# First loads by one queue in order of need, the first quarter multiplied pass by pass, and VectorE's early work in another order

**Profiler page.** The page is one execution under the profiler, slowest core; times in us unless marked ns, Lnnn a source line. Parts: engine busy times, 40 slices in busy tenths (PEclk is TensorE's granted clock), DMA queues, the critical chain, the costliest instruction groups (busy, mean ns, idle before and its releaser), DMA issues. The chain is left out here.

```text
span 1080.9 us, 16397 instructions
## 1 busy us (share of the span) xinstructions
PE 1063.5 (98%) x5577; PEld 868.9 (80%) x5577; DVE 520.8 (48%) x974; ACT 324.2 (30%) x534; POOL 44.2 (4%) x119
## 2 busy tenths in 40 slices
PE   8999999999999999999999999999999999999996
PEld 5777777787888888888888888888888888888885
DVE  5688877542235444513444443134544512465667
ACT  4434445422322222322222223322222322222332
POOL 2101001000000000000000000000000000230000
PEclk9999999999999999999999999999999999999999
DMA  8576553211111101101210110112011100401121
GB/s 302 190 249 193 171 182 115 82 44 39 40 57 53 46 25 47 48 0 43 82 47 24 47 47 24 39 29 81 25 46 47 47 0 0 142 27 44 48 86 56
DMA packets 30122, 78.80 MB, mean 73 GB/s; under 512 B 3151, under 2 KB 13641, under 8 KB 26758
## 3 DMA queue, kind: packets, MB, share of 16 engines
q1 hardware_dynamic: 28102, 67.41, 19.2%
q0 software_dynamic: 1696, 9.90, 2.6%
q10 hardware_dynamic: 288, 1.05, 0.3%
HBM read 60.97 MB, written 17.38 MB: 72 GB/s over the span
## 5 line engine op out<-in xcount | busy, mean ns | idle before, releaser
L73 PE MATMUL sps<-hT_hi,qt_hi 128*128 128x512 f32 (+1 forms) x480 | 178.4, 372 | 0.0
L75 PE MATMUL sps<-hT_hi,qt_lo 128*128 128x512 f32 (+1 forms) x480 | 170.0, 354 | 0.0
L74 PE MATMUL sps<-hT_lo,qt_hi 128*128 128x512 f32 (+1 forms) x480 | 168.9, 352 | 0.0
L73 PE MATMUL wps<-g_hi,pt_hi 128*128 128x512 f32 (+1 forms) x400 | 157.0, 392 | 0.0
L74 PE MATMUL wps<-g_lo,pt_hi 128*128 128x512 f32 (+1 forms) x400 | 156.0, 390 | 0.0
L75 PE MATMUL wps<-g_hi,pt_lo 128*128 128x512 f32 (+1 forms) x400 | 155.9, 390 | 0.0
L1143 DVE TENSOR_TENSOR pt_lo<-tps,pt_hi 128x512 fp32r<-128x512 f32 (+1 forms) x120 | 66.5, 557 | 163.7 <-ACT pt_hi L1029 86.7
L1029 ACT CAST pt_hi<-tps 128x512 fp32r<-128x512 f32 (+1 forms) x120 | 57.3, 481 | 263.0 <-PE tps L891 263.0
L75 PEld LDWEIGHTS sps<-hT_hi,qt_lo 128*128 128x128 f32 x480 | 90.8, 189 | 13.6
L74 PEld LDWEIGHTS sps<-hT_lo,qt_hi 128*128 128x128 f32 x480 | 91.1, 190 | 11.0
L73 PEld LDWEIGHTS sps<-hT_hi,qt_hi 128*128 128x128 f32 x480 | 90.9, 189 | 10.4
(11 more groups left out here) (227 smaller groups left out, 1569.9 us busy)
## 6 DMA issues: line engine op xcount, KB each, us to landing
logs_in<-log_counts SPq DMA_DIRECT2D x40, 625.0 KB, 3.8
log_counts<-log_round SPq DMA_DIRECT2D x40, 157.0 KB, 3.0
raw<-in_Wv SPq DMA_DIRECT2D x4, 1024.0 KB, 5.9
raw<-in_Ws SPq DMA_DIRECT2D x4, 1024.0 KB, 5.9
M_all<-m_out SPq DMA_DIRECT2D x16, 256.0 KB, 4.0
A_all<-o_a SPq DMA_DIRECT2D x16, 256.0 KB, 4.9
a_raw<-A_all POOLq DMA_DIRECT2D x4, 1024.0 KB, 5.2
raw<-in_Wl SPq DMA_DIRECT2D x3, 1024.0 KB, 9.4
```

Source lines behind the costliest of these rows:

```text
L73: nc.tensor.matmul(out, l_hi, r_hi, start=start, stop=False, skip_group_check=True)
L74: nc.tensor.matmul(out, l_hi, r_lo, start=False, stop=False, skip_group_check=True)
L75: return nc.tensor.matmul(out, l_lo, r_hi, start=False, stop=stop, skip_group_check=True)
```

**Timings so far.**

- time, median of 3 runs: 1081.71 us (1081.65 to 1082.0)
- profiled execution: time, span: 1082.6 us, 1080.9 us
- TensorE matmuls, busy: 1063.5 us (98%)
- VectorE, busy: 520.8 us (48%)
- ScalarE, busy: 324.2 us (30%)
- 0 to 9 us: TensorE, VectorE busy: 4.19 us, 1.29 us
- 24 to 29 us: TensorE, VectorE busy: 3.58 us, 4.86 us
- 40 to 50 us: TensorE, VectorE busy; granted clock: 9.04 us, 5.16 us; 0.83

**Reference program.**

```python
h = relu(layernorm(x))
q, k, v = (h @ Wq + bq), (h @ Wk + bk), (h @ Wv + bv)      # 4 heads of 512
alpha = einsum('ehc,ehc->eh', q[dst], k[src]) / sqrt(512)  # one number an edge and head
attn = segment_softmax(alpha, dst)
agg = segment_sum(attn * v[src], dst)                      # 1250 x 2048
x_attn = agg + h @ Wskip + bskip
y = x_attn @ Wlin + blin + x_attn[:, :512]
return x + gamma * layernorm(y) + beta
```

**Change tried.** The first quarter of Wq still comes by ScalarE's queue. All else of the first two matrices goes by SyncE's queue in the order second quarter of Wk, of Wq, third and fourth quarters of Wk, of Wq, then the biases, then the third matrix (Wv), which stood ahead of the biases. VectorE casts the high part of Wq's first quarter, ScalarE that of Wk's. TensorE runs 15 matmuls on zeros; for the first quarter it does the four high-by-high matmuls, then the four of one low part, then the four of the other, each pass behind a wait of its own. The transposition of the window numbers follows the second quarter. On VectorE the identity's addition to Wl and the third low part go behind the flags, and the fourth low part goes ahead of the values `vals` and no longer behind them.

```diff
--- before.py
+++ after.py
@@ -48,7 +48,7 @@
 
 HT_AT = 91456
 
-WARM = 14
+WARM = 15
 SCALE = float(D) ** -0.5
 BIG = 1e30
 COUNT_SCALE = 4.0
@@ -59,6 +59,9 @@
 CH_N = [(0, 512), (512, 1024), (1024, N)]
 
 X_PARTS = [(0, NT // 2), (NT // 2, NT - 1)]
+
+
+PARTS = [(0, 1), (1, 2), (2, KT)]
 
 TG = [(0, 4), (4, 8), (8, NT)]
 
@@ -211,13 +214,13 @@
         dst_in, src_in, bias_in, row_in = sem("dst_in"), sem("src_in"), sem("bias_in"), sem("row_in")
         x_in = [sem(f"x_in{k}") for k in range(len(X_PARTS) + 1)]
         raw_in = [sem(f"raw_in{j}") for j in range(RAWS)]
-        first_in = [[sem(f"first_in{j}{c}") for c in range(2)] for j in range(2)]
+        first_in = [[sem(f"first_in{j}{c}") for c in range(3)] for j in range(2)]
         pad_done, consts, tiny_done, zero_done = sem("pad_done"), sem("consts"), sem("tiny_done"), sem("zero_done")
         step_d, dw_done, gt_done, vals_done, rng_done = (sem("dve_step"), sem("dw_done"), sem("gt_done"),
                                                          sem("vals_done"), sem("rng_done"))
         stats_done, var_done, std_done, norm_done = sem("stats_done"), sem("var_done"), sem("std_done"), sem("norm_done")
         h_done, gt_read = sem("h_done"), sem("gt_read")
-        first_hi, first_lo, w_hi_done, w_lo_done, eye_added = (sem("first_hi"), sem("first_lo"), sem("w_hi_done"),
+        first_hi, first_q, first_lo, w_hi_done, w_lo_done, eye_added = (sem("first_hi"), sem("first_q"), sem("first_lo"), sem("w_hi_done"),
                                                                sem("w_lo_done"), sem("eye_added"))
         bias_ready, picks_ready = sem("bias_ready"), sem("picks_ready")
         m0_done, m0_taken = sem("m0_done"), sem("m0_taken")
@@ -260,13 +263,19 @@
                 rows = dram["L"][r * KW * WIN:(r + 1) * KW * WIN, :].rearrange("(k d) (a c) -> (d a) k c", k=KW, a=BLK)
                 sp.dma_start(rows, logs[r % LOG_SLOTS][:, :, :]).then_inc(logs_stored[r % LOG_SLOTS], 16)
 
-            m, h = LOADS[0]
-            sp.dma_start(raw[0][:, 0, :], io[NAMES[m]][h][:, 0, :]).then_inc(first_in[0][0], 16)
+            def load_part(n, k):
+                m, h = LOADS[n]
+                a, b = PARTS[k]
+                sp.dma_start(raw[n][:, a:b, :], io[NAMES[m]][h][:, a:b, :]).then_inc(first_in[n][k], 16)
+
+            load_part(0, 0)
             sp.dma_start(dst_i[:, :], io["dst"]).then_inc(dst_in, 16)
-            sp.dma_start(raw[0][:, 1:KT, :], io[NAMES[m]][h][:, 1:KT, :]).then_inc(first_in[0][1], 16)
-            load(2)
+            for k in (1, 2):
+                for n in range(2):
+                    load_part(n, k)
             for n, name in enumerate(("bq", "bk", "bv", "bs")):
                 sp.dma_start(bias[:, n, :], io[name]).then_inc(bias_in, 16)
+            load(2)
             load(3)
             sp.dma_start(src_i[:, :], io["src"]).then_inc(src_in, 16)
             load(4)
@@ -392,10 +401,9 @@
 
             m, h = LOADS[1]
             act.dma_start(raw[1][:, 0, :], io[NAMES[m]][h][:, 0, :]).then_inc(first_in[1][0], 16)
-            act.dma_start(raw[1][:, 1:KT, :], io[NAMES[m]][h][:, 1:KT, :]).then_inc(first_in[1][1], 16)
             for c in range(KT):
-                for n in range(2):
-                    act.wait_ge(first_in[n][min(c, 1)], 16)
+                for n in range(2 if c else 1):
+                    act.wait_ge(first_in[n][min(c, 2)], 16)
                     nc.scalar.copy(w_hi[n][:, c, :], raw[n][:, c, :]).then_inc(first_hi, 1)
             for n in range(2, HIS):
                 split_hi(n)
@@ -440,7 +448,10 @@
 
             def first_lo_of(c):
                 for n in range(2):
-                    dve.wait_ge(first_hi, 2 * c + n + 1)
+                    if (c, n) == (0, 1):
+                        dve.wait_ge(first_q, 1)
+                    else:
+                        dve.wait_ge(first_hi, 2 * c + n if c else 1)
                     nc.vector.tensor_tensor(w_lo[n][:, c, :], raw[n][:, c, :], w_hi[n][:, c, :].bitcast(F32),
                                             ALU.subtract).then_inc(first_lo, 1)
 
@@ -484,6 +495,8 @@
                 nc.vector.tensor_reduce(bkq4[:, :], bkq[:, :].rearrange("p (h c) -> p h c", h=H), AX_X,
                                         ALU.add).then_inc(picks_ready, 1)
 
+            dve.wait_ge(first_in[1][0], 16)
+            nc.vector.tensor_copy(w_hi[1][:, 0, :], raw[1][:, 0, :]).then_inc(first_q, 1)
             first_lo_of(0)
             dve.wait_ge(dst_in, 16)
             step(nc.vector.tensor_scalar(dw_i[:, :], dst_i[:, :], WIN.bit_length() - 1, None, ALU.arith_shift_right))
@@ -491,8 +504,6 @@
             for c in range(1, KT):
                 first_lo_of(c)
             prepare_biases()
-            add_eye()
-            split_lo(2)
             dve.wait_ge(gt_done, 1)
             for b in range(TB):
                 nc.vector.tensor_reduce(ends[:, b, 0:1], gps[b], AX_X, ALU.min)
@@ -508,13 +519,15 @@
                 last = nc.vector.scalar_tensor_tensor(out=flag[:, b, :], in0=win_i[:, :], scalar=ends[:, b, 1:2],
                                                       in1=flag0[:, b, :], op0=ALU.is_le, op1=ALU.mult)
             step(last)
+            add_eye()
+            split_lo(2)
+            split_lo(3)
             for b in range(TB):
                 nc.vector.tensor_scalar(vals_of[:, b, 0, :], flag[:, b, :], down[:, b:b + 1], None, ALU.mult)
                 last = nc.vector.tensor_scalar(vals_of[:, b, 1, :], flag[:, b, :], up[:, b:b + 1], None, ALU.mult)
             step(last)
             step(nc.vector.tensor_tensor(vals[:, :, :], vals_of[:, 0, :, :], vals_of[:, 1, :, :], ALU.max))
             nc.vector.tensor_tensor(vals[:, :, :], vals[:, :, :], vals_of[:, 2, :, :], ALU.max).then_inc(vals_done, 1)
-            split_lo(3)
             dve.wait_ge(src_in, 16)
             nc.vector.tensor_copy(dstf[:, :], dst_i[:, :])
             step(nc.vector.tensor_copy(srcf[:, :], src_i[:, :]))
@@ -709,13 +722,27 @@
             pe.wait_ge(zero_done, 1)
             for _ in range(WARM):
                 nc.tensor.matmul(wbank[0][:, 0:KW * SB], zero16[:, 0:P], zero16[:, :], start=True, stop=True)
-            for c in range(KT):
+
+            pe.wait_ge(first_hi, 1)
+            pe.wait_ge(first_q, 1)
+            for m in range(KT):
+                nc.tensor.matmul(bps[m][:, :], w_hi[1][:, 0, m * P:(m + 1) * P], w_hi[0][:, 0, :], start=True,
+                                 stop=False, skip_group_check=True)
+            pe.wait_ge(first_lo, 1)
+            for m in range(KT):
+                nc.tensor.matmul(bps[m][:, :], w_hi[1][:, 0, m * P:(m + 1) * P], w_lo[0][:, 0, :], start=False,
+                                 stop=False, skip_group_check=True)
+            pe.wait_ge(first_lo, 2)
+            for m in range(KT):
+                nc.tensor.matmul(bps[m][:, :], w_lo[1][:, 0, m * P:(m + 1) * P], w_hi[0][:, 0, :], start=False,
+                                 stop=False, skip_group_check=True)
+            for c in range(1, KT):
                 pe.wait_ge(first_lo, 2 * c + 2)
                 for m in range(KT):
-                    last = chunk_of(bps[m][:, :], QM, KM, 0, m, c, c == 0, c == KT - 1)
+                    last = chunk_of(bps[m][:, :], QM, KM, 0, m, c, False, c == KT - 1)
                     if c == KT - 1:
                         last.then_inc(m0_done, 1)
-                if c == 0:
+                if c == 1:
                     pe.wait_ge(consts, 1)
                     pe.wait_ge(dw_done, 1)
                     for b in range(TB):
```

**Estimate beforehand.** It took TensorE as the bound (1063.5 of 1080.9 us busy), with the counts bounding the saving at the first window: of 4 us at A only 2.1 remain, 1081.7 - 2.1 = 1079.6 us, range 1077.8 to 1081.2.

**After the run.** About level: a run takes 0.31% less time than it did.

| | before | after |
|---|---|---|
| time, median of 9 runs | 1082.0 us (1081.61 to 1082.99) | 1078.49 us (1078.07 to 1079.81) |
| ratio after / before | | 0.9969, 95% interval 0.9959 to 0.998 |
| span of the profiled execution | 1080.9 us | 1076.7 us |
| TensorE matmuls, busy | 1063.5 us | 1060.2 us |
| VectorE, busy | 520.8 us | 520.6 us |

The kernel became 3.5 us faster (0.31%; by the interval between 2.2 and 4.4 us); 2.1 us were forecast. TensorE has the same matrices to multiply; its idle time (span less busy) falls by 0.9 us and its busy time by 3.3 us, as fewer matmuls ran at half rate. Neither number says what set the time.

What follows compares the result with a forecast made beforehand.

Steps and rivals of the forecast that it cites:

- their terms: VectorE's work before the picks: 1.2 us of subtractions done earlier, the rest landing 0.9 us earlier, taken off together.
- almost 4 us at A: Product behind the first quarter: fourth low part there near 24.4, not 28.21; only 2.1 us remain, TensorE idling at first window.
- The forecast of 2.1 us for the picks: End of the first window's counting on VectorE: ranges from 33.78 to 31.7, picks from 43.02 to 40.9 us.
- its two terms: VectorE ahead of the picks: second quarter's 1.2 us of subtractions done earlier; the rest lands 0.9 us earlier.
- VectorE works without a gap: VectorE in the kernel before: from 13.11 us on its work was taken to have no gap.
- The start of the first quarter: TensorE's first matmuls: with VectorE's cast and the high-by-high pass needing no low part, begin near 7.4 instead of 8.63 us.
- the next wait: TensorE's wait at 28.21 us for the fourth low part; the early start's gain of 1.2 to 3 us lasts only until it.
- The step that made the forecast too small: Behind the picks: TensorE's small matmuls wait for them, so 2.1 us come off the whole time, 1081.7 to 1079.6.
- The early clock: First quarter on TensorE: twelve matmuls 0.43 us apart, later ones 0.23; with a shorter gap the slow stretch may end earlier.
- a second slow stretch: After added TensorE idle time: eight matmuls at 0.43 instead of 0.23 us, 1.6 us, part of the slower case, 1083.3 us.
- The way to a slower time: Biases issued behind more data hold VectorE 2 us, a second slow stretch follows: 1083.3 us; chance of slower 0.05.

**Why the prediction was right in direction and too small.**

- **Main cause.** VectorE, not TensorE, sets the time until the counts' windows run: its unbroken work to the chunk ranges, the one-hots and the picks. Up to the sixth window TensorE still waits for VectorE's one-hots (0.36 us at 62.03 in the changed kernel). The change has three of the six subtractions on the rest of the first matrices done before that unbroken work begins (1.8 us) and takes out a wait of 0.21 us for the matrix Wl; in the profiled executions the work also began 0.37 us earlier (12.74 instead of 13.11). The ranges came at 31.12 instead of 33.60 and the picks 2.45 us earlier. One more subtraction of 2.28 us put behind everything that TensorE's next product needs raised the time from 1078.49 to 1081.05 us; with TensorE's first quarter begun 1.44 us later it was 1078.75, the same within the intervals.
- **That the loads and VectorE's order need each other** wasn't said in the prediction, which counted their terms together. With VectorE's old order put back (Wl's addition and the third low part ahead of the ends and flags again, the fourth low part behind the values), the early loads made VectorE wait 2.66 us for Wl, and the time was 1081.83 us, beside 1081.87 before: no gain. With the new order alone, and loads and first quarter as before, it was 1080.78 us (0 to 2.2 us less by the interval). Both together, with the first quarter done as before, gave 1079.28 us.
- **That almost 4 us at A shrink at the first window** was right: A of head 0 started 4.24 us earlier, TensorE then idled 0.99 us at the first window, and the matmuls that need the picks came 2.45 us earlier.
- **The forecast of 2.1 us for the picks** was mis-sized by 0.35 us, and its two terms came near by luck. It took 1.2 us of subtractions out of the unbroken work and let it begin 0.9 us earlier; the trace shows 1.8 and 0.37, a sum that is 0.1 larger, and 0.21 us of waiting for Wl, where the prediction said that VectorE works without a gap. Even the 0.37 isn't shown to come from the change: over five kernels with the new loads the work began between 12.74 and 13.54 us, over three with the old between 12.96 and 13.20.
- **The start of the first quarter** was forecast near 7.4 us and came at 6.26. The cast of Wk's first quarter on ScalarE, which the prediction didn't move, began at 5.49 instead of 6.63 us (between 5.49 and 6.25 in the five kernels with the new loads, between 6.37 and 6.63 in the three with the old). The forecast needed none of it, as it let this head start end at the next wait.
- **The step that made the forecast too small** is the last one: that behind the picks the 2.1 us stay as they are. VectorE bounds TensorE for the next windows too, and its gap behind the picks fell from 2.91 to 1.86 us. That is the two loads of the next chunk range into its registers, 2.13 us before and 1.08 after. This 1.05 us, and 0.25 at the third window, make 3.75 us with the 2.45 in the trace; the last 0.45 of the 4.2 us between the profiled executions is mostly a gap of 0.48 us in VectorE's last operations that is gone. The medians differ by 3.5 us, so each piece is known to some tenths only. VectorE's new order alone showed the same of the gap: 1.75 us, and 1.1 us gained, of which the picks' own shift is only 0.46.
- **The early clock** went as was thought possible: the first quarter's passes ran with matmuls about 0.23 to 0.25 us apart, not 0.43. It isn't shown to be worth anything: with the first quarter as before, begun 1.39 us later and its first seven matmuls at 0.43 us spacing, the kernel kept 2.6 of the 3.5 us. Of what it lost, 0.4 us is the gap in VectorE's last operations, and its picks were late by 0.37 us for a later landing.
- **The slow stretch of B** (eight matmuls at 0.43 us before, none after) is no part of the gain. Taken away in the kernel before, by seven matmuls on zeros in the gap ahead of it, it left the time at 1081.82 beside 1081.87 us: TensorE then waited 1.25 us for VectorE's one-hots instead. The prediction feared a second slow stretch from added idle time; in the changed kernel's profile even the one that there was is gone.
- **The way to a slower time**, biases landing late, didn't come: VectorE prepared them from 14.56 us on without a wait.

Open: why the register loads take 0.3 us in some places and up to 1.45 us in others. In the profiles, the kernels with VectorE's old order had 855 to 1451 ns for the first of the two and 623 to 1027 for the second, those with the new order 302 to 772 and 299 to 304; this was not tried apart. The order is not the whole of it, as the changed kernel has loads of up to 1.22 us at other windows. Nor are busy DMA engines: they were busy all of 43 to 44 us in the kernel before (share 1.01), in the middle of its long loads, but with VectorE's new order alone a load of 0.30 us stands at 43.4, where their share was 1.02. Open too is why the gap of 0.48 us in VectorE's last operations, some 1070 us in, comes and goes with the way the first quarter is done. Nor is it shown whether the passes of the first quarter bring a part of the 0.8 us between 1079.28 and 1078.49, since the intervals of the two ratios overlap.

**What to carry to other kernels.**

When TensorE shows 98% busy, its few waits may still all belong to one other engine: add up that engine's unbroken work to the last thing that it hands over (here the picks and the one-hots), and price a change by when that work begins and what leaves it, not by how early TensorE starts. An earlier load pays only if the order of the engine behind it has other work to fill the wait for the next load. A stretch at half clock costs nothing where the engine that feeds the next matmuls is later still; the row behind the stretch tells. A longer one can cost: with VectorE's work 2.2 us later, TensorE ran at half rate until 48.1 us and waited for nothing behind it, and its seventh window closed 0.6 us later than the picks alone explain.

**What was not expected of the hardware.**

- A load of one number from SBUF into VectorE's registers took 0.31 us at the median of 80 and 1.45 us at most in the kernel before (1.22 at most after). Two of them stand ahead of every window's one-hots, and no busy time counts them: the timeline shows the gap as "issue".
- The clock's drop doesn't follow from the idle time just ahead alone: behind 0.96 us of idle time and 1.02 us of tiny matmuls the kernel before had eight matmuls at 0.43 us, while behind 1.47 us and 1.02 us the changed kernel had none. With the first quarter done as before, also behind 1.47 us, the changed kernel had six.
